# Ten places for strip pieces in place of nine, the first layer's sums kept in another tile, and the last piece worked off in two row halves

## What was changed

The place where `hT` and `nT` lay becomes a tenth place for pieces. `hT` moves to `cen` (its sixth bank to `t_sb`), `nT` to `cen` too; the centred sums of layer 0 are scaled into `f_sb`, and `c1` and `x1` lie in `res`. Piece 7 is now the only one that SyncE loads alone; ScalarE issues its half of pieces 8 and 9 between the two layernorms. The last piece arrives as two row halves, each with a semaphore; each half is turned, multiplied into a PSUM bank of its own, copied, multiplied with the weights, added up and stored by itself.

```diff
-    SLOTS = 9
+    SLOTS = 10
...
-        TEMP = SLOTS * SLOT
-        hT = big[:, TEMP:TEMP + 6 * 512].rearrange("p (b n) -> p b n", b=6)
-        NT0 = TEMP + 6 * 512
-        assert NT0 + 2 * GW <= RING * CHUNK
-        nT = big[:, NT0:NT0 + 2 * GW].rearrange("p (u r) -> p u r", u=2)
+        assert SLOTS * SLOT == RING * CHUNK
...
-        x1 = cen
+        c1 = res
+        x1 = res
+
+        cen_banks = cen[:, :, :].rearrange("p t e -> p (t e)").rearrange("p (b n) -> p b n", b=5)
+        t_line = t_sb[:, :, :, :].rearrange("p u b e -> p (u b e)")
+        nT = cen_banks[:, 0:2, :]
+
+        def hT(b):
+            return cen_banks[:, b, :] if b < 5 else t_line[:, 4 * P:8 * P]
...
+        def sums(R, half):
+
+            return H[3] if R == GROUPS - 1 and half else H[R % 2]
...
-        SP_ALONE = (7, 8)
+        SP_ALONE = (7,)
+        LATER = (8, 9)
...
# SyncE
-            for n in range(UNITS):
+            for n in range(UNITS - 1):
...
-            sp.wait_ge(obuf_ready, GROUPS)
-            for n in range(0, 3):
-                dst, src = last_rows(n)
-                sp.dma_start(dst, src).then_inc(stored_last, 16)
+
+            sp.wait_ge(unit_used, UNITS - SLOTS)
+            for r, there in enumerate((unit_full[(UNITS - 1) % SLOTS], last_full)):
+                for g in range(2):
+                    dst, src = strips(g, UNITS - 1)[r]
+                    sp.dma_start(dst, src).then_inc(there, 16)
+            for r in range(2):
+                sp.wait_ge(obuf_ready, GROUPS + r)
+                for j in range(2):
+                    dst, src = last_rows(r, j)
+                    sp.dma_start(dst, src).then_inc(stored_last, 16)
...
# TensorE
+            def last_out(r):
+
+                R = GROUPS - 1
+                pe.wait_ge(fT_ready, R + 1)
+                pe.wait_ge(nT_ready, R + 1 + r)
+                if r == 0:
+                    pe.wait_ge(o1_ready, R)
+                    pe.wait_ge(o2_ready, R)
+                to = (TR, LATE)[r]
+                pe.matmul(to[:, 0:P], fT[:, R % 2, r, :], w1T[:, :], start=True, stop=True)
+                for s in range(2):
+                    n = 2 * r + s
+                    mm = pe.matmul(to[:, (4 + s) * E:(4 + s + 1) * E], nT[:, R % 2, n * P:(n + 1) * P], w2T[:, :],
+                                   start=True, stop=True)
+                mm.then_inc(out_psum, 1)
...
-            group_out(GROUPS - 1)
+            R, n = GROUPS - 1, UNITS - 1
+            for r in range(2):
+                pe.wait_ge(unit_t_full, n + 1 + r)
+                for c in range(8):
+                    if r == 1 and c == 4:
+                        last_out(0)
+                    a = HALF * (c % 2)
+                    mm = pe.matmul(sums(R, r)[a:a + HALF, 256 * r:256 * r + 256], f_sb[:, column_tile(2, c), :],
+                                   piece(n)[:, 8 * r:8 * r + 8, c * BLK:(c + 1) * BLK], start=False,
+                                   stop=(c >= 6), skip_group_check=True)
+                mm.then_inc(unit_used, 1)
+            last_out(1)
...
# ScalarE
             act.activation(s2[:, :], s1[:, :], ACT.Sqrt).then_inc(hstd_ready, 1)
+            for n in LATER:
+                act_strips(n)
             for b in C1_ORDER:
...
-                act.activation(sq[:, tiles(b), :], cen[:, tiles(b), :], ACT.Square).then_inc(c1sq_ready, 1)
+                act.activation(sq[:, tiles(b), :], c1[:, tiles(b), :], ACT.Square).then_inc(c1sq_ready, 1)
...
-                until = min(UNITS, R * HALVES + max(8, 13 - R))
+                until = min(UNITS, R * HALVES + max(8, 14 - R))
...
# VectorE
+            def turn_last():
+                n = UNITS - 1
+                for r in range(2):
+                    if r == 0:
+                        dve.wait_ge(unit_full[n % SLOTS], loaded(n))
+                    else:
+                        dve.wait_ge(last_full, 4 * 16)
+                    blocks = piece(n)[:, 8 * r:8 * r + 8, :].rearrange("p b (c k) -> p b c k", k=BLK)
                     dve.transpose(blocks, blocks).then_inc(unit_t_full, 1)
...
-                dve.tensor_tensor(cen[:, tiles(b), :], midg[b][:, :].rearrange("p (t e) -> p t e", t=CT),
+                dve.tensor_tensor(f_sb[:, tiles(b), :], midg[b][:, :].rearrange("p (t e) -> p t e", t=CT),
                                   both(rs[:, tiles(b)], CT), ALU.mult).then_inc(cr_ready, 1)
...
-                    dve.tensor_tensor(cen[:, tiles(b), :], cen[:, tiles(b), :], res[:, tiles(b), :], ALU.add)\
+                    dve.tensor_tensor(c1[:, tiles(b), :], f_sb[:, tiles(b), :], res[:, tiles(b), :], ALU.add)\
                         .then_inc(c1_ready, 1)
...
+            def last_out(r):
+                R, q = GROUPS - 1, slice(2 * r, 2 * r + 2)
+                cols = (TR, LATE)[r][:, :].rearrange("p (w q e) -> p w q e", q=G, w=2)[:, :, 0:2, :]
+                t = slice(MAIN + 4 * (R - 8) + 2 * r, MAIN + 4 * (R - 8) + 2 * r + 2)
...
+                dve.tensor_tensor(o1[:, q, :], cols[:, 1], both(rdeg[:, t], 2), ALU.mult).then_inc(o1_ready, 1)
+                dve.tensor_tensor(o2[:, q, :], cols[:, 0], x1[:, t, :], ALU.add).then_inc(o2_ready, 1)
...
+                dve.tensor_tensor(obuf[:, R % 2, q, :], o1[:, q, :], o2[:, q, :], ALU.add).then_inc(obuf_ready, 1)
...
-            group_out(GROUPS - 1)
+            turn_last()
+            for r in range(2):
+                last_out(r)
```

More of the change, by code:

```diff
@@ L210, in gnn_kernel @@
         x1_ready = sem("x1_ready")
+        last_full = sem("last_full")
         unit_t_full = sem("unit_t_full")
@@ L265, in loaded @@
         def loaded(n):
-            return sum(4 * 16 * (2 if m % HALVES == 4 and m // HALVES >= 8 else 1)
+            return sum(4 * 16 * (2 if m % HALVES == 4 and m // HALVES >= 8 and m < UNITS - 1 else 1)
                        for m in range(n % SLOTS, n + 1, SLOTS))
@@ L286, in hT_tiles @@
             if r < G:
-                return hT[:, r, :].rearrange("p (s j k) -> p s j k", j=4, s=4)
-            return hT[:, r, :].rearrange("p (r s j k) -> p r s j k", r=2, j=4, s=2)
+                return hT(r).rearrange("p (s j k) -> p s j k", j=4, s=4)
+            return hT(r).rearrange("p (r s j k) -> p r s j k", r=2, j=4, s=2)
         def main_cols(r, s):
-            return hT[:, r, s * P:(s + 1) * P]
+            return hT(r)[:, s * P:(s + 1) * P]
         def rest_cols(r, s):
             n = r % 2 * 2 + s
-            return hT[:, 4 + r // 2, n * P:(n + 1) * P]
+            return hT(4 + r // 2)[:, n * P:(n + 1) * P]
         def two_tiles(bank, s):
@@ L301, in gnn_kernel, with last_rows @@
         means = per_tile[:, 0:2 * TILES].rearrange("p (c t) -> p c t", c=2)
-        def last_rows(n):
-            R, j, r = GROUPS - 1, n // 2, n % 2
+        def last_rows(r, j):
+            R = GROUPS - 1
             return out_rest[2 * (R - 8) + r, j], obuf[BLK * j:BLK * j + BLK, R % 2, 2 * r:2 * r + 2, :]
@@ L369, in _ @@
                 pool.wait_ge(cr_ready, b + 1)
-                pool.tensor_tensor(cen[:, tiles(b), :], cen[:, tiles(b), :], res[:, tiles(b), :], ALU.add)\
+                pool.tensor_tensor(c1[:, tiles(b), :], f_sb[:, tiles(b), :], res[:, tiles(b), :], ALU.add)\
                     .then_inc(c1_pool, 1)
@@ L375, in _ @@
             for b in range(BANKS):
-                pool.tensor_tensor(x1[:, tiles(b), :], cen[:, tiles(b), :], both(x1_mean[:, tiles(b)], CT), ALU.add)\
+                pool.tensor_tensor(x1[:, tiles(b), :], c1[:, tiles(b), :], both(x1_mean[:, tiles(b)], CT), ALU.add)\
                     .then_inc(x1_ready, 1)
@@ L391, in _ @@
                 else:
-                    for n in range(6, 8):
-                        dst, src = last_rows(n)
+                    for j in range(2, 4):
+                        dst, src = last_rows(0, j)
                         pool.dma_start(dst, src).then_inc(stored[R % 2], 16)
@@ L576, in _ @@
                     pe.wait_ge(nT_ready, R - 1)
-                for j in range(HALVES):
+                for j in range(HALVES if R < GROUPS - 1 else HALVES - 1):
                     v, n = j // 2, R * HALVES + j
@@ L584, in _ @@
                     for c in range(blocks):
-                        if n == UNITS - 1 and c == blocks // 2:
-                            pe.wait_ge(unit_t_full, n + 2)
                         a = HALF * (c % 2)
-                        mm = pe.matmul(H[R % 2][a:a + HALF, rows_in], f_sb[:, column_tile(v, c), :],
-                                       piece(n)[:, :, c * BLK:(c + 1) * BLK], start=(j == 0 and c < 2),
+                        mm = pe.matmul(sums(R, j % 2)[a:a + HALF, rows_in], f_sb[:, column_tile(v, c), :],
+                                       piece(n)[:, :, c * BLK:(c + 1) * BLK],
+                                       start=(c < 2 and (j == 0 or j == 1 and R == GROUPS - 1)),
                                        stop=(j == HALVES - 1 and c >= blocks - 2), skip_group_check=True)
@@ L655, in _ @@
```

(47 more changed lines are left out.)

## What the kernel has to compute

```python
# x: 5120 x 64, adj: 5120 x 5120, all float32
h = maximum(layernorm(x), 0)
# layer 0
u = par_u[0] * par_u[1] * (diag_u[:, None] * h[:2048] @ W_u) + h[:2048]
i = par_i[0] * par_i[1] * (diag_i[:, None] * h[2048:] @ W_i) + h[2048:]
e = concatenate([u, i])
s = adj @ (adj.T @ e)
x = x + layernorm(s) * ln_gamma + ln_beta + h
# layer 1
f = maximum(layernorm(x), 0)
neigh = (adj @ f) / (adj.sum(axis=1, keepdims=True) + 1)
out = x + concatenate([f, neigh], axis=-1) @ W.T          # W: 64 x 128
```

## Baseline

| what | value |
|---|---|
| median of 3 runs | 680.43 us (680.18 to 680.58) |
| profiled execution, its own time | 679.88 us |
| span of the profiled execution | 678.1 us |
| PE busy | 597.5 us (88%) |
| DVE busy | 510.4 us (75%) |
| ACT busy | 110.1 us (16%) |
| HBM read | 211.21 MB, 313 GB/s over the span |

### Its profile

How to read it: one execution, slowest core, us unless ns; L and a number is a source line. 1 busy time by engine, 2 the same in 40 slices (tenths; PEclk the granted TensorE clock), 3 DMA queues, 4 the chain that set the end, 5 groups by cost and what they waited for, 6 DMA issues and landing times. The chain is left out here.

```text
span 678.1 us, 16172 instructions
## 1 busy us (share of the span) xinstructions
PE 597.5 (88%) x7390; PEld 376.5 (56%) x7390; DVE 510.4 (75%) x325; ACT 110.1 (16%) x376; POOL 56.3 (8%) x79
## 2 busy tenths in 40 slices
PE   3799999999999999999998999988887777578675
PEld 3565666666666666666665696645544534345352
DVE  7898666666666696666668889599998877778783
ACT  4122222222222211112222240000000000000000
POOL 2740000000000000000000022001101101010120
PEclk9899999999999999999999988989999989998898
DMA  9999999999999999999999999999999999999990
GB/s 249 348 348 350 344 344 344 343 341 339 324 301 304 293 293 294 301 310 311 309 198 220 294 287 245 360 360 373 357 369 366 358 365 356 365 355 358 362 328 12
DMA packets 178808, 214.89 MB, mean 317 GB/s; under 512 B 12572, under 2 KB 137252, under 8 KB 178740
## 3 DMA queue, kind: packets, MB, share of 16 engines
q1 hardware_dynamic: 142912, 160.76, 75.9%
q10 hardware_dynamic: 34260, 51.79, 23.9%
q0 software_dynamic: 1568, 1.31, 0.6%
HBM read 211.21 MB, written 1.31 MB: 313 GB/s over the span
## 5 line engine op out<-in xcount | busy, mean ns | idle before, releaser
L785 DVE STREAM_TRANSPOSE big<-big 128x2048 f32<-128x2048 f32 x100 | 221.8, 2279 | 98.8 <-PE TT L433 98.7
L808 DVE STREAM_TRANSPOSE big<-big 128x4096 f32<-128x4096 f32 (+1 forms) x51 | 220.3, 4346 | 33.5 <-DMA big<-in_adj_dram 33.5
L588 PE MATMUL H<-big,e_sb 128*64 128x256 f32 (+1 forms) x1440 | 192.3, 422 | 52.5 <-DVE big L808 50.5
L433 PE MATMUL TT<-big,e_sb 128*64 128x256 f32 x1600 | 177.8, 382 | 4.3 <-issue 4.3
L588 PEld LDWEIGHTS H<-big,e_sb 128*64 128x64 f32 x1440 | 106.9, 142 | 133.6 <-DVE big L808 55.1
L456 PE MATMUL H<-big,t_sb 32*64 32x512 f32 x2560 | 177.8, 590 | 0.0
L433 PEld LDWEIGHTS TT<-big,e_sb 128*64 128x64 f32 x1600 | 115.3, 138 | 58.9 <-issue 4.4
L641 ACT COPY t_sb<-TR 32x126 f32<-32x126 f32 x320 | 81.7, 255 | 275.7 <-PE TR L445 262.7
L463 PE MATMUL H<-big,t_sb 32*64 32x256 f32 x1280 | 105.0, 374 | 2.1 <-issue 2.1
L456 PEld LDWEIGHTS H<-big,t_sb 32*64 32x64 f32 x2560 | 92.5, 131 | 18.4 <-DVE big L785 6.5
L463 PEld LDWEIGHTS H<-big,t_sb 32*64 32x64 f32 x1280 | 50.1, 131 | 55.1 <-PE H L463 27.4
(11 more groups left out here) (131 smaller groups left out, 196.3 us busy)
## 6 DMA issues: line engine op xcount, KB each, us to landing
big<-in_adj_dram SPq DMA_DIRECT2D x100, 1024.0 KB, 12.0
big<-in_adj_dram SPq DMA_DIRECT2D x100, 512.0 KB, 17.5
big<-in_adj_dram ACTq DMA_DIRECT2D x92, 512.0 KB, 17.6
big<-in_adj_dram SPq DMA_DIRECT2D x8, 256.0 KB, 15.6
big<-in_adj_dram ACTq DMA_DIRECT2D x8, 256.0 KB, 14.8
big<-in_x_dram SPq DMA_DIRECT2D x5, 256.0 KB, 5.7
res<-cen ACTq DMA_DIRECT2D x16, 64.0 KB, 5.8
out_dram<-obuf POOLq DMA_DIRECT2D x32, 32.0 KB, 5.3
```

The costliest lines, as they stand in the source:

```text
L433: mm = pe.matmul(TT[a:a + HALF, 0:CW], e_sb[:, CT * R + q, :], natural(s)[:, q, :], start=(R == 0 and q < 2), stop=(R == CHUNKS - 1 and q ...
L588: mm = pe.matmul(H[R % 2][a:a + HALF, rows_in], f_sb[:, column_tile(v, c), :], piece(n)[:, :, c * BLK:(c + 1) * BLK], start=(j == 0 and c ...
L785: dve.transpose(blocks, blocks).then_inc(flipped, 1)
L808: dve.transpose(blocks, blocks).then_inc(unit_t_full, 1)
```

## Measured

New time over old: 1.0102, so slower.

The changed kernel is slower: 687.50 us (median of 8 runs, 684.76 to 690.59) against 680.38 us for the old one (median of 8 runs on the same chips, 679.07 to 681.80). The ratio is 1.0102, 95% interval 1.0073 to 1.0131, so +7.0 us where 7.5 us less had been forecast.

What follows compares the result with a forecast made beforehand. The prediction took the second pass to be bound by its loads: 680.4 us, less 5 for bytes landed earlier between the passes and 2.5 at the tail, gave 672.9 us, range 670.0 to 677.0.

Steps and rivals of the forecast that it cites:

- The second pass is bound by its loads.: Second pass, 428 to 660 us: loads run at a steady 361 GB/s and VectorE waits for them before the last piece.
- Both queues together reach 361 GB/s between the passes, so 1.7 MB more have landed, worth 5 us.: Between the passes, from about 398 us: sharing pieces 8 and 9 lands 1.7 MB more, worth 4.7 us, counted as 5.
- What is gained early is kept, since the stream behind it is steady.: Second pass: what counts is bytes landed when the stream becomes steady and what follows its last byte; no later loss charged.
- ScalarE's four issues fit into its 4.01 us of idle time.: ScalarE before its squares: four strip issues take 3.8 us, it was idle for 4.01 us, so nothing is charged.
- the rival named in the forecast: Between the passes: ScalarE held about 11 us by four issues, squares some 8 us later, end near 682 us; slower: 0.06.
- The end gains 2.5 us.: After the last byte: one 2.25 us transpose mostly leaves the path, smaller work saves 1.8, giveback 0.7 and 0.8; about 2.5 us.

## Looking back

### Why the prediction was wrong

The main cause of the loss is that the change put the two load queues out of step. SyncE loads the strips of partitions 0 to 63 of each piece, ScalarE those of 64 to 127, and a piece is usable when both halves are there. Every fifth piece comes in packets of 1 KB, the others in packets of 2 KB. In the old kernel ScalarE's queue entered these fifth pieces 0.5 to 1.8 us behind SyncE's. In the changed one SyncE still loads all of piece 7 while ScalarE already loads its halves of 8 and 9: up to the end of piece 9 SyncE has 4.2 MB to move, ScalarE 2.1. ScalarE's queue enters piece 9, the first 1 KB piece of this stretch, 2.6 us ahead. Its lead is 1.4 us at 563 us; then it runs dry and is 7 to 8 us behind. From 428 to 660 us the loads then run at 347 instead of 361 GB/s. Moving a single strip of piece 9 from SyncE to ScalarE in the changed kernel brought that back to 361 GB/s, though ScalarE was then held by its issues and the second pass began 6.5 us late (ratio to the old kernel 0.9978). Moving one the other way in the old kernel made it 2.1% slower, at 344 GB/s, with 0.96 MB of the loss before 428 us. That is a cause shown from both sides.

Step by step:

- *"The second pass is bound by its loads."* It held: every kernel whose stream ran at 344 to 348 GB/s from 428 to 660 us was slower than the old one, by 0.70% to 2.1%, and none of the others was.
- *Both queues together reach 361 GB/s between the passes, so 1.7 MB more have landed, worth 5 us.* It failed: from 404 to 412 us both queues moved bytes and had 216 GB/s together, as SyncE alone had before. SyncE was then in the upper partitions of piece 7, where ScalarE's half of piece 8 goes too. When SyncE took piece 7's upper strips first, so that the two wrote different halves, the rate from 408 to 412 us was 334 GB/s. Also, ScalarE's queue, whose strips were issued from 397.9 us, moved only 0.08 MB from 400 to 404 us. What was gained by 428 us was 0.93 MB, or 2.6 us. The Trainium skill ("SBUF — State Buffer", section "Door 1: The DMA port swizzle") says that partitions 0 to 63 share 8 of 16 ports, 64 to 127 the other 8, and that 8 ports approach about 218 GB/s; the trace agrees, with 210 to 218 GB/s in the old kernel from 400 to 418 us, where SyncE's strips of one half at a time are alone.
- *What is gained early is kept, since the stream behind it is steady.* The sum held this without saying it: it put what the change does to the stream after 428 us at nothing. This is the step that turned the sign. The steady 361 GB/s was a property of two queues in step. Out of step, one queue moves 1 KB packets while the other moves 2 KB ones; they get equal numbers of packets (503 and 501 in 4 us), and together 330 GB/s. The Trainium skill ("DMA: Bandwidth & Descriptors", section "Issuing engines are not separate DMA queues") says that DMAs of different issuing engines run on the same 16 DMA engines and interleave; the equal packet counts agree. Where the packets differ almost without exception, in 3 us of the old kernel with one strip moved to SyncE, each queue moves 314 of them, at 203 and 110 GB/s. That the 2 KB queue is then near the 210 to 218 GB/s that one half of the partitions was seen to take, and the other, packet for packet, at half of that, is an inference from these numbers. The 1 KB packets by themselves cost little: with both queues in them the old kernel had 348 GB/s. To 560 us the queues' being out of step cost 2.9 us.
- The rest, 6.6 us from 560 to 640 us, has three parts. The stretch where ScalarE's queue ran dry, with 216 GB/s from 588 to 596 us where the old kernel had 354, cost 3.1 us. From 560 to 588 us, with ScalarE's queue still in front, 0.9 us was lost, and from 596 to 640 us, with ScalarE's queue now 7 to 8 us behind, 2.7 us (338 GB/s against 360). ScalarE issues five pieces at a time after it has copied a finished group; that the group was late because SyncE's halves were is argued, not shown. Letting ScalarE issue two pieces further ahead removed the gap (362 GB/s there) but left the kernel 0.70% slower than the old one in place of 1.02%, with overlapping intervals: its queue stayed 2.5 to 3.1 us ahead throughout.
- *ScalarE's four issues fit into its 4.01 us of idle time.* It held: the wait ahead of the squares was still 4.01 us. A fifth issue was enough for the rival named in the forecast: ScalarE was then held 11.5 us, the squares began 8 us late and the second pass 6.5.
- *The end gains 2.5 us.* It held in size: the last piece in two halves, alone on the old kernel, took 0.44% off, 3.0 us (1.0 to 5.0). In the changed kernel's profile it is there as well: from the last loaded byte to the end 14.5 us against 16.5, although one stretch of products took 5.36 us instead of 3.67 (the granted clock was 0.72 on average from 669 to 675 us, 1.00 in the old kernel from 662 to 672). It could not make up for a last byte that came 8.9 us later.

With piece 7 shared as well, so that nothing collides and the queues enter the 1 KB pieces within 0.1 us of each other, the ten places and the new end took 1.20% off (0.9880), 8.2 us. A saving of the forecast's size was there to be had, with one piece more shared than the change shares; the change as made did not reach it.

### What to carry to other kernels

When a load is split over two queues and needs both halves, its rate belongs to the pair: before redistributing strips, count the bytes that each queue has to move up to the next common point, and which partitions both write at each moment. A surplus that only one queue gains is not progress. It can persist, as the 2.5 to 3.1 us of lead did when ScalarE was let issue further ahead, or turn over, as in the changed kernel, where the queue in front ran dry and fell 7 to 8 us behind. A steady rate in the profile is a state of the program, not a constant to divide by.

### What was not expected of the hardware

- Two queues writing the same half of the partitions shared 207 to 225 GB/s (404 to 412 us of the changed kernel); on different halves they had 334 GB/s from 408 to 412 us when SyncE loaded piece 7's upper strips first, and 354 and 345 GB/s from 404 to 412 us when piece 7 was shared.
- Two busy queues got equal numbers of packets, whatever their sizes: 503 and 501 packets, but 0.79 and 0.53 MB; 314 and 314, but 0.61 and 0.33 MB. With both in 1 KB packets they had 348 GB/s together, with one in 1 KB and one in 2 KB packets 314.
- A load queue that had all but run empty moved the first bytes of its next strips about 6 us after they were issued, while the other queue was busy: issued from 589.3 us, first bytes at 595.5 in the changed kernel; issued from 564.5, first bytes at 570.5 in the old kernel with one strip moved to SyncE.
- Four strip issues on ScalarE between the passes took 2.5 to 3.9 us, and 6.1 us where two more strips had been issued 8 us earlier; five took 11.6 us, and ScalarE's next work waited for the last.
